# Per-tile biases from one product with a 0/1 matrix in place of a load per tile, and a reciprocal root that carries minus half the root

## The chip, the cores and the metric

The kernel runs on one core of a Trainium2 chip. The metric is device microseconds (us) of one execution, lower is better. Several executions are timed; one more is taken with the hardware profiler, and all rows below come from that one.

## The reference

Input x is 4 sequences of 1024 tokens, 128 wide. The layer is a sandwich: half a routed feed-forward network (FFN), a linear recurrent unit (LRU), half the same FFN again, each on the layer norm of x, each added to x.

```
x = x + 0.5 * ffn(layernorm(x))
x = x + lru(layernorm(x))        # xs[l] = Lambda*xs[l-1] + B x[l];  Re(C xs) + D x
x = x + 0.5 * ffn(layernorm(x))

layernorm(x) = (x - mean) / sqrt(var + 1e-5)
ffn(x): logits = x @ router_w.T + router_b             # 8 experts
        top 2 experts of a token, weights = softmax of the two logits
        expert e: h = x @ w1[e].T + b1[e]  (1024 wide);  (silu(h[:512]) * h[512:]) @ w2[e].T + b2[e]
        sum of the two outputs, weighted
```

Only the two chosen experts of a token are computed. What matters here: the first product of an expert has the bias `b1[e]`, 1024 values, which the kernel holds as 8 columns of 128 partitions for each of the 8 experts; and every layer norm needs `1/sqrt(var + eps)`.

## The kernel before, in words

Each FFN (f = 0 and f = 1) sorts its 8192 (token, expert) rows into slots by expert and computes them in 39 tiles (`NTILE`) of 256 rows (`SLOT`); every tile belongs to one expert. VectorE (DVE) routes a sequence at a time: `choose` picks the two experts, `slots` gives every row its place, GpSimd (POOL) sends the rows to DRAM with an indirect DMA (L459). From the counts `tile_table` works out which tile begins where, TensorE (PE) turns that column into a row (`tile_row_of`, L1263), and `tile_list` splits every entry into an address (`toff_i`) and an expert (`tex_i`). That is done once for f = 0 (list 0, all 39 tiles) and twice for f = 1: list 1 with the first 17 tiles (`KNOWN` = 17), which are known when three of the four sequences are routed, and list 2 with the rest, made in the background of f = 1's own tiles (`late_sequence`), because the fourth sequence is routed only then.

The tile loop is written as one program per engine; semaphores order them. For tile t:

- SyncE (SP) runs `load`: it reads the tile's address into a register (L372), issues a transposing DMA of the tile's rows (L382, into one of 4 buffers `xt_t`), a small DMA of row numbers and weights (L386, `meta`), reads the tile's expert into a register (L389) and issues a DMA from SBUF to SBUF that copies that expert's 8 bias columns into `bias[:, t % 4, :]` (L392). In 8 of the tiles (4 to 11 of f = 0, 9 to 16 of f = 1) it also issues a padding write (`pad`, L360 and L361); before the first of f = 1 it waits for `s_ends`, which DVE raises in `late_sequence` (L1124).
- PE runs `up` for four blocks j: 6 products each (L1357 to L1359), and beside them `down` of tile t - 2 (L1371 to L1379). It starts a tile when its `xt_t` has landed. In tiles 0 to 16 of f = 1 it has 4 PSUM banks for `up`, else 6.
- ScalarE (ACT) runs `gates` (Silu with the bias as operand, L603), a cast (L611), and the scaling of the result (L621). Before a tile's first gate it waits for the tile's bias DMA (`s_bias`).
- DVE runs `activate` (adds the second bias and multiplies, L1141) and `act_low` (L1147), and in the gaps background work.
- POOL sends the results to DRAM (L476). When all are there, SP loads them back (L420) and DVE adds them (L1025).

Ahead of f = 0's tiles the weights are loaded by SP into 4 staging buffers (L352, L353), split into two fp16 parts by ACT (`weight_high`, L569) and DVE (`weight_low`, L884). Experts 4 to 7 reuse the buffers, so the load of expert 7 waits for `weight_low(3)`, and PE's first tile waits for `weight_low(7)`. DVE's order there is written out by hand: `choose` of the four sequences, `weight_low(0)` to `(2)` in between, `tile_table`, `tile_list`, then `weight_low(3)` to `(7)`.

The reciprocal root (`scales`, L755 to L763) is on DVE: a bit-trick guess and three Newton steps of three instructions each, on [128, 8 or 16] values. `linked` marks an instruction for whose result the next one waits. `together` runs several such chains in turns. `scales` is called 10 times.

Of the kernel before, what the change touches and what calls it, by code (L numbers as in the profile page):

```python
# [13 lines left out]
P = 128  # L14
# [42 lines left out]
def macaron_block(nc, x, nu_log, theta_log, b_re, b_im, c_re_t, c_im_t, d_vec, gamma_log,  # L57
                  router_t, router_b, w1_t, b1_t, w2_t, b2, out):
    ctx = ExitStack()
    with ctx:  # L60
# [19 lines left out]
        guess_i = sb("guess_i", [P, 2, GT], I32)  # L80
# [17 lines left out]
        bias = sb("bias", [P, STEP, 2 * HB])  # L98
# [37 lines left out]
        entry = sb("entry", [P, 1])  # L136
        entry_i = sb("entry_i", [1, NTILE], I32)
# [3 lines left out]
        toff_i = sb("toff_i", [1, 2, NTILE], I32)  # L141
        tex_i = sb("tex_i", [1, 2, NTILE], I32)
# [3 lines left out]
        lacks = sb("lacks", [P, LATE, HALVES - 1, NE])  # L146
# [65 lines left out]
        s_b1u = sem("s_b1u")  # L212
        s_rstd = sem("s_rstd")
# [23 lines left out]
        s_bias = [sem(f"s_bias{i}") for i in range(STEP)]  # L237
# [73 lines left out]
        def list_row(n):  # L311

            return t_ps[1][0:1, SEGS:SEGS + NTILE] if n == 2 else list_ps[0:1, 0:NTILE]
# [18 lines left out]
        def _(sp):  # L332
# [22 lines left out]
            for f in range(2):  # L355
# [153 lines left out]
        def _(act_e):  # L509
# [75 lines left out]
            for g in range(BATCH):  # L585
                if g + 1 < BATCH:
                    normalise(number["ffn", 0, g + 1])
                    high_part(0, g + 1)
                    if g > 0:
                        weight_high(g - 1)  # L590
                    transposed(number["ffn", 0, g + 1])
                else:
                    second_bias()
                    for e in range(BATCH - 2, NE - 3):
                        weight_high(e)
                exp_dif(0, g)
                second_row(0, g)
            for e in range(NE - 3, NE):
                weight_high(e)

            def gates(f, t, j, n):
                act_e.wait_ge(s_up[j], n(1))
                nc.scalar.activation(gate[:, j, :], up_bank(f, t, j)[:, 0:SLOT], ACT.Silu, scale=1.0 / WS,  # L603
                                     bias=bias[:, t % STEP, j:j + 1]).then_inc(s_gate[j], 1)
# [20 lines left out]
            def tile(f, t, n, dma):  # L625

                act_e.wait_ge(s_bias[t % STEP], dma(STEP, 16))
# [16 lines left out]
            for f in range(2):  # L644
# [31 lines left out]
        def _(dve):  # L676
# [51 lines left out]
            V.tensor_scalar(tile_row[:, :], rev_f[:, 2 * NE:], float(NE * SLOT), None, ALU.mult)  # L728
# [4 lines left out]
            link(ins)  # L733

# [10 lines left out]
            def scales(n, count):  # L745
# [7 lines left out]
                r, r_i, half_i = rstd[:, of, :], rstd[:, of, :].bitcast(I32), guess_i[:, of, :]  # L753
                v, square, minus_half_v = [newton[:, i, of, :] for i in range(3)]
# [85 lines left out]
            def tile_table(n, seqs):  # L840
# [27 lines left out]
                V.tensor_scalar(entry[:, :], at_tile[:, :], float(NE), float(NOWHERE), ALU.add, ALU.min)                    .then_inc(s_entry, 1)  # L868

            def tile_list(n, f, lo, hi):  # L870
# [227 lines left out]
            weight_low(1)  # L1098
            weights_and_slots(0, 2)
# [4 lines left out]
            together(tile_list(0, 0, 0, NTILE))  # L1104
            dve.wait_ge(s_small, 16 * 10)
            V.tensor_scalar(b1g[:, :, HB:2 * HB], b1g[:, :, HB:2 * HB], WS, None, ALU.mult).then_inc(s_b1u, 1)
# [8 lines left out]
            def late_sequence():  # L1115
# [14 lines left out]
                yield from tile_list(2, 1, KNOWN, NTILE)  # L1130
# [6 lines left out]
            def activate(f, t, j, n):  # L1137
# [3 lines left out]
                V.scalar_tensor_tensor(act[:, j, :], up_bank(f, t, j)[:, SLOT:], bias[:, t % STEP, HB + j:HB + j + 1],  # L1141
# [8 lines left out]
            def tile(f, t, n, dma):  # L1150

                activate(f, t, 0, n)
# [17 lines left out]
            for f in range(2):  # L1170
                if f > 0:
# [8 lines left out]
                    for g in range(BATCH):  # L1180
# [14 lines left out]
                        if g == LATE - 1:  # L1195
                            together(tile_table(1, LATE), row_weights(1, g), slots(1, g))
                            together(tile_list(1, 1, 0, KNOWN))
# [12 lines left out]
        def _(pe):  # L1210
# [64 lines left out]
            for g in range(BATCH):  # L1275
# [3 lines left out]
                rank(0, g)  # L1279
            tile_row_of(0)  # L1280

# [102 lines left out]
            for f in range(2):  # L1384
                b = f * NTILE
                if f > 0:
# [22 lines left out]
                    tile_row_of(1)  # L1409
                else:  # L1410
                    pe.wait_ge(s_wl, 2 * NE)
                    pe.wait_ge(s_b2, 4)
                pe.wait_ge(s_tab, f + 1)

                expert = {0: expert_of(f, 0)}
                for t in range(NTILE + LAG):
                    if t < NTILE:
                        pe.wait_ge(s_xt[t % STEP], 16 * sent_before(f, t + STEP))
# [15 lines left out]
                    if f > 0 and t == LISTED:  # L1434
                        tile_row_of(2)

# [36 lines left out]
```

## Time and profile before

| | |
|---|---|
| median of 3 runs | 535.17 us (533.45, 535.17, 536.69) |
| profiled execution, its own time | 533.42 us |
| its span, first to last instruction | 531.7 us |
| mean granted TensorE clock over the span | 0.909 |
| busy share of the span: PE, DVE, ACT, POOL | 83%, 81%, 68%, 57% |
| bias loads (L392) | 78, of 4.0 KB each |

The 1.7 us between span and own time lie outside the first and the last instruction. Times in rows are us from the start of the span. A row of the timeline is: start, duration, engine, line, operation, tiles written<-read, shapes, number of instructions merged, and in brackets how long the engine was idle before it and what released it.

### The profile page before, as it was taken

The page shows a single profiled execution, that of the slowest core. Times are in us where ns is not written, and L with a number is a line of the kernel's source. Part 1 is how long each engine was busy: PE and PEld are TensorE (multiplying, and loading weights), DVE is VectorE, ACT ScalarE, POOL GpSimd, SP SyncE. Part 2 cuts the span into 40 slices and gives each one's busy share as a digit, 9 for nine tenths or more (in the row PEclk, how much of TensorE's full clock was granted, in tenths as well). Part 3 has the DMA queues.
Part 4 walks back from the last instruction along what each step waited for, and adds up shares of the span by engine and source line. Part 5 has one row for each costly group of instructions (what it writes and reads, how often), then busy time and mean ns, then how long its engine had stood idle before and what let it go on. Part 6 is the DMA issues. An engine that isn't in the chain of part 4 may idle for free.

```text
span 531.7 us, 15985 instructions
## 1 busy us (share of the span) xinstructions
PE 442.8 (83%) x4657; PEld 392.7 (74%) x4657; DVE 428.1 (81%) x1400; ACT 359.5 (68%) x805; POOL 303.0 (57%) x307
## 2 busy tenths in 40 slices
PE   6762079989999999989798984799997999999940
PEld 2652059968988999975688974598886889999940
DVE  8888969867989898859998998689986577777781
ACT  3899348866878777874416653588776688888830
POOL 1177877777777555552000677777677754554460
PEclk9555579999999999999997998799999999999985
DMA  7433744434443333337000111544345333223276
GB/s 261 158 112 109 167 86 113 103 104 85 86 81 81 73 60 52 64 80 264 2 0 2 37 50 56 92 85 88 82 108 98 87 71 76 54 57 75 48 238 237
DMA packets 94563, 50.27 MB, mean 95 GB/s; under 512 B 81902, under 2 KB 84720, under 8 KB 94484
## 3 DMA queue, kind: packets, MB, share of 16 engines
q1 hardware_dynamic: 85396, 32.31, 26.6%
q0 software_dynamic: 9088, 16.94, 11.0%
q8 instruction: 45, 0.74, 0.6%
q14 instruction: 34, 0.28, 0.2%
HBM read 17.25 MB, written 23.24 MB: 76 GB/s over the span
## 4 chain that ended last, share of the span: by engine, by line
PE 31%; DVE 21%; SPq 20%; issue 10%; DMA 8%; ACT 6%; POOL 4%; DVEq 0%; POOLq 0%; ACTq 0%
SPq L382 7%; PE bank L1357 5%; PE bank L1359 5%; PE bank L1358 5%; DMA y<-yout,meta 3%; SPq L392 3%; POOL rows L459 3%; SPq L386 3%; PE bank L1377 3%; PE bank L1378 3%; PE bank L1379 3%; SPq L389 2%; SPq L372 2%; ACT xn L521 2%; DVE wst L1141 2%
## 5 line engine op out<-in xcount | busy, mean ns | idle before, releaser
L476 POOL DMA_INDIRECT y<-yout,meta x156 | 163.9, 1051 | 103.9 <-ACT yout L621 54.2
L459 POOL DMA_INDIRECT rows<-rows,slot_i x128 | 137.0, 1071 | 111.8 <-DVE slot_i L834 72.8
L1141 DVE SCALAR_TENSOR_TENSOR wst<-bank,bias,wst 128x256 f32<-128x256 f32 x312 | 148.5, 479 | 64.7 <-ACT wst L603 62.5
L1357 PE MATMUL bank<-xt_t,w1h 128*128 128x256 f16 x624 | 172.8, 277 | 31.5 <-DVE w2l L884 15.8
L603 ACT ACTIVATE wst<-bank,bias 128x256 f32<-128x256 f32 x312 | 145.3, 473 | 55.8 <-PE bank L1359 37.3
L1358 PE MATMUL bank<-xt_t,w1h 128*128 128x256 f16 x624 | 172.5, 276 | 0.0
L1359 PE MATMUL bank<-xt_t,w1l 128*128 128x256 f16 x624 | 172.5, 276 | 0.0
L1377 PE MATMUL bank<-w2h,wst 128*128 x624 | 121.6, 219 | 1.1 <-DVE wst L1147 0.6
L1379 PE MATMUL bank<-w2h,wst 128*128 x624 | 120.0, 219 | 0.0
L1378 PE MATMUL bank<-w2l,wst 128*128 x624 | 120.0, 219 | 0.0
L1147 DVE TENSOR_TENSOR wst<-wst 128x512 f16<-128x512 f32 x156 | 107.6, 690 | 5.2 <-ACT wst L611 4.3
L611 ACT CAST wst<-wst 128x512 f16<-128x512 f32 x156 | 95.6, 613 | 18.5 <-DVE wst L1141 14.9
L1357 PEld LDWEIGHTS bank<-xt_t,w1h 128*128 x624 | 61.9, 99 | 40.2 <-issue 35.2
L521 ACT ACTIVATE xn<-xres,shift,rstd 128x128 f32<-128x128 f32 x96 | 38.3, 482 | 48.3 <-DVE shift L763 48.3
L1359 PEld LDWEIGHTS bank<-xt_t,w1l 128*128 x624 | 62.0, 99 | 8.1
L1377 PEld LDWEIGHTS bank<-w2h,wst 128*128 128x128 f16 x624 | 60.9, 98 | 7.3 <-issue 4.4
L1358 PEld LDWEIGHTS bank<-xt_t,w1h 128*128 x624 | 62.0, 99 | 4.4
L1378 PEld LDWEIGHTS bank<-w2l,wst 128*128 128x128 f16 x624 | 60.9, 98 | 2.3
L1379 PEld LDWEIGHTS bank<-w2h,wst 128*128 128x128 f16 x624 | 61.0, 98 | 0.0
L621 ACT ACTIVATE yout<-bank,meta 128x128 f32<-128x128 f32 x156 | 48.4, 363 | 2.8 <-PE bank L1379 2.5
L1234 PEld LDWEIGHTS bank<-rwt,xnt 128*128 128x128 f32 x128 | 22.1, 268 | 1.7 <-issue 1.6
L1234 PE MATMUL bank<-rwt,xnt 128*128 128x8 f32 x128 | 22.4, 312 | 1.0 <-ACT xnt L535 1.0
(216 smaller groups left out, 501.9 us busy)
## 6 DMA issues: line engine op xcount, KB each, us to landing
wst<-in_w_t SPq DMA_DIRECT2D x8, 512.0 KB, 5.3
yin<-y SPq DMA_DIRECT2D x8, 512.0 KB, 5.9
y<-yout,meta POOLq DMA_INDIRECT x156
rows<-padrow SPq DMA_DIRECT2D x18, 130.0 KB
xres<-in_x SPq DMA_DIRECT2D x8, 256.0 KB, 5.1
wst<-in_w_t SPq DMA_DIRECT2D x8, 256.0 KB, 6.1
rows<-rows,slot_i POOLq DMA_INDIRECT x128, 2.4
wst<-y SPq DMA_DIRECT2D x4, 512.0 KB, 6.1
```

Source lines behind the costliest of these rows:

```text
L459: pool.indirect_dma_start(out=rows_dram[f], out_offset=bass.IndirectOffsetOnAxis(ap=slot_i[:, k, f, g, t:t + 1], axis=0), in_=rows[:, k, g ...
L476: pool.indirect_dma_start(out=y_dram[f], out_offset=bass.IndirectOffsetOnAxis(ap=meta_i[:, t % METAS, r, 0:1], axis=0), in_=yout[:, t % OU ...
L603: nc.scalar.activation(gate[:, j, :], up_bank(f, t, j)[:, 0:SLOT], ACT.Silu, scale=1.0 / WS, bias=bias[:, t % STEP, j:j + 1]).then_inc(s_g ...
L611: nc.scalar.copy(acth[:, t % BUFS, 2 * half:2 * half + 2, :], act[:, 2 * half:2 * half + 2, :]).then_inc(s_acth[half], 1)
L1141: V.scalar_tensor_tensor(act[:, j, :], up_bank(f, t, j)[:, SLOT:], bias[:, t % STEP, HB + j:HB + j + 1], gate[:, j, :], ALU.add, ALU.mult) ...
L1147: V.tensor_tensor(actl[:, t % BUFS, h2, :], act[:, h2, :], acth[:, t % BUFS, h2, :], ALU.subtract).then_inc(s_actl[half], 1)
L1357: T.matmul(o, w1h[:, bass.ds(at, P)], xt_t[:, t % STEP, 0, :], start=True, stop=False)
L1358: T.matmul(o, w1h[:, bass.ds(at, P)], xt_t[:, t % STEP, 1, :], start=False, stop=False)
L1359: ins = T.matmul(o, w1l[:, bass.ds(at, P)], xt_t[:, t % STEP, 0, :], start=False, stop=True)
L1377: T.matmul(o, acth[:, t % BUFS, c, rs], w2h[:, bass.ds(at, P)], start=False, stop=False)
L1378: T.matmul(o, acth[:, t % BUFS, c, rs], w2l[:, bass.ds(at, P)], start=False, stop=False)
L1379: ins = T.matmul(o, actl[:, t % BUFS, c, rs], w2h[:, bass.ds(at, P)], start=False, stop=(c == HB - 1 and r == 1))
```

## The change

Two parts. First, the biases of all tiles of a list are made at once: `b1g` is transposed once to [64, 128] (PE `bias_rows`, ACT copies it to `b1t`); the list product now gives the row of entries on 64 partitions (one for each pair of expert and block) instead of one; DVE compares them into a 0/1 matrix `chosen` [64, 8 blocks x tiles]; PE multiplies `b1t` with it (`tile_biases`), and the result [128, 8 x tiles] is copied to SBUF as `bias[:, block, tile]`, by ACT for lists 0 and 1, by DVE in tile 14 for list 2. SP's expert read, bias DMA and the wait in front of it go, as does ACT's wait per tile. New waits: PE, ACT and DVE wait for `s_bias` before tile 0 of each FFN and before tile 17 of f = 1. The scaling of `b1g` by DVE moves from behind `tile_list` to behind `weight_low(1)`, with its wait for the ten small loads (`s_small`), and SP's wait for it (`s_b1u`) goes.

Second, the Newton steps carry r and -v*r/2 together: two links a step instead of three, the guess in one instruction: 12 instructions with 9 links where there were 14 with 12.

```diff
@@ SP, load
-                    expert = sp.value_load(tex_i[0:1, f, t:t + 1], min_val=0, max_val=NE - 1)
-                    wait(sp, s_act[HB - 1], n(1 - STEP))
-                    sp.dma_start(bias[:, t % STEP, :].unsqueeze(1), b1g[:, bass.ds(expert, 1), :])\
-                        .then_inc(s_bias[t % STEP], 16)
...
-                sp.wait_ge(s_b1u, 1)
@@ ACT
+            act_e.wait_ge(s_b1t, 1)
+            nc.scalar.copy(b1t[0:SEGS, :], y_ps[0][0:SEGS, 0:P]).then_inc(s_b1c, 1)
             for e in range(NE - 3, NE):
                 weight_high(e)
+            def list_biases(n):
+                lo, hi = list_of[n]
+                act_e.wait_ge(s_btab, n + 1)
+                nc.scalar.copy(bias[:, :, lo:hi], bias_of(n)).then_inc(s_bias, 1)
...
-                act_e.wait_ge(s_bias[t % STEP], dma(STEP, 16))
+                if f > 0 and t == KNOWN:
+                    act_e.wait_ge(s_bias, 3)
...
                 table_for(ACT.Silu, 1 + 2 * f)
+                list_biases(f)
+                act_e.wait_ge(s_bias, f + 1)
                 if f > 0:
                     normalise(number["ffn", 1, LATE])
@@ DVE, at the start
+            V.tensor_scalar(row_i[:, 0:1], rev_i[:, 2 * NE:], NE.bit_length() - 1, None, ALU.logical_shift_right)
+            link(V.tensor_scalar(row_i[:, 1:2], rev_i[:, 2 * NE:], NE - 1, None, ALU.bitwise_and))
+            V.tensor_copy(expert_at[:, :], row_i[0:SEGS, 0:1])
+            V.tensor_copy(of_row[:, :], row_i[0:SEGS, 1:2])
+            V.tensor_scalar(of_block[:, :], rev_f[0:SEGS, 0:NE], -1.0, float(NE), ALU.mult, ALU.add)
...
+            link(V.tensor_scalar(of_block[:, :], of_block[:, :], of_row[:, :], None, ALU.is_equal))
@@ DVE, scales
                 yield from linked(V.tensor_scalar(v, seen_of[:, :, :, 1], EPS, None, ALU.add))
-                V.tensor_scalar(minus_half_v, v, -0.5, None, ALU.mult)
-                yield from linked(V.tensor_scalar(half_i, v.bitcast(I32), 1, None, ALU.logical_shift_right))
-                yield from linked(V.tensor_scalar(r_i, half_i, -1.0, float(0x5f3759df), ALU.mult, ALU.add))
-                for _ in range(3):
-                    yield from linked(V.tensor_tensor(square, r, r, ALU.mult))
-                    yield from linked(V.tensor_tensor(square, square, minus_half_v, ALU.mult))
-                    yield from linked(V.scalar_tensor_tensor(r, square, 1.5, r, ALU.add, ALU.mult))
+                yield from linked(V.tensor_scalar(r_i, v.bitcast(I32), -0.5, float(0x5f3759df), ALU.mult, ALU.add))
+                yield from linked(V.scalar_tensor_tensor(minus_half_root, v, -0.5, r, ALU.mult, ALU.mult))
+                for step in range(3):
+                    yield from linked(V.tensor_tensor(product, minus_half_root, r, ALU.mult))
+                    ins = V.scalar_tensor_tensor(r, product, 1.5, r, ALU.add, ALU.mult)
+                    if step < 2:
+                        ins = V.scalar_tensor_tensor(minus_half_root, product, 1.5, minus_half_root, ALU.add, ALU.mult)
+                    yield from linked(ins)
@@ DVE, tile_list
-                V.tensor_scalar(tex_i[:, f, lo:hi], entry_i[:, lo:hi], NE - 1, None, ALU.bitwise_and)
+                ins = V.tensor_scalar(tex_i[:, f, lo:hi], entry_i[:, lo:hi], NE - 1, None, ALU.bitwise_and)
                 V.tensor_scalar(toff_i[:, f, lo:hi], entry_i[:, lo:hi], NE.bit_length() - 1, None,
                                 ALU.logical_shift_right).then_inc(s_tab, 1)
+                yield from linked(ins)
+                yield from linked(V.tensor_scalar(of_expert[:, lo:hi], tex_i[:, f, lo:hi], expert_at[:, :], None,
+                                                  ALU.is_equal))
+                V.tensor_tensor(chosen[:, :, lo:hi], of_expert[:, lo:hi].unsqueeze(1).to_broadcast([SEGS, 2 * HB, hi - lo]),
+                                of_block[:, :].unsqueeze(2).to_broadcast([SEGS, 2 * HB, hi - lo]), ALU.mult)\
+                    .then_inc(s_chosen, 1)
@@ DVE, order at the start, and its tiles
             weight_low(1)
+            dve.wait_ge(s_small, 16 * 10)
+            V.tensor_scalar(b1g[:, :, HB:2 * HB], b1g[:, :, HB:2 * HB], WS, None, ALU.mult).then_inc(s_b1u, 1)
             weights_and_slots(0, 2)
...
+                if f > 0 and t == LISTED + 4:
+                    dve.wait_ge(s_btab, 3)
+                    V.tensor_copy(bias[:, :, KNOWN:], bias_of(2)).then_inc(s_bias, 1)
@@ PE
-                T.matmul(list_row(n), entry[:, :], ident[:, 0:NTILE], start=True, stop=True).then_inc(s_listed, 1)
+                T.matmul(list_row(n), ones32[:, :], entry[:, :], start=True, stop=True).then_inc(s_listed, 1)
+            def bias_rows():
+                pe.wait_ge(s_b1u, 1)
+                T.transpose(y_ps[0][0:SEGS, 0:P], b1g[:, :, :].rearrange("p e j -> p (e j)"), ident[:, :])\
+                    .then_inc(s_b1t, 1)
+            def tile_biases(n):
+                lo, hi = list_of[n]
+                pe.wait_ge(s_chosen, n + 1)
+                if n == 0:
+                    pe.wait_ge(s_b1c, 1)
+                T.matmul(bias_of(n), b1t[0:SEGS, :], chosen[:, :, lo:hi], start=True, stop=True).then_inc(s_btab, 1)
...
                 rank(0, g)
+                if g == 2:
+                    bias_rows()
             tile_row_of(0)
+            tile_biases(0)
...
+                pe.wait_ge(s_bias, f + 1)
...
+                    if f > 0 and t == LISTED + 2:
+                        tile_biases(2)
```

Smaller: `entry` becomes a diagonal [128, 39] in place of a column, `lacks` becomes fp16, `tex_i` and `toff_i` stand on 64 partitions.

## Rows read from the trace of the kernel before

**Rows 1.** The page's chain that ended last, shares of the span by engine.
```profile
PE 31%; DVE 21%; SPq 20%; issue 10%; DMA 8%; ACT 6%; POOL 4%; DVEq 0%; POOLq 0%; ACTq 0%
```

**Rows 2.** Waits, whole span: who waited for whom, total, times, longest.
```profile
ACT wst L603 <- DMA bias<-b1g: 15.0, 18, 2.2
...
PE bank L1357 <- DMA xt_t<-rows: 13.0, 10, 4.8
```

**Rows 3.** Windows of L1357 (8 a tile): stretch, length, busy PE and PEld (count), clock.
```profile
77.70:229.58 151.88, 78.55 (x288) 28.10 (x288) 1.00 0.40 82
184.80:225.50 40.70, 21.80 (x80) 7.81 (x81) 1.00 0.32 59
376.92:434.54 57.62, 26.23 (x96) 9.35 (x97) 1.00 0.43 95
```

**Rows 4.** Chain in order of time, SP's sequencer in one tile of f = 0.
```profile
64.42 1.24 SPq L382
...
66.34 0.28 SPq L389
...
67.56 0.32 SPq L372
...
68.28 1.22 SPq L382
```

**Rows 5.** Timeline of SP, f = 1, tiles 9 to 11.
```profile
375.81 0.38 SPq L361 DMA_DIRECT2D rows<-padrow  x1
376.89 1.23 SPq L382 DMA_TRANSPOSE xt_t<-rows  x1
...
381.84 1.22 SPq L382 DMA_TRANSPOSE xt_t<-rows  x1
```

**Rows 6.** Waits of SP's queue, whole span.
```profile
SPq L360 <- DVE pad_i L1124: 2.9, 1, 2.9
```

**Rows 7.** Timeline of PE: the first products of f = 1's tiles 0 and 10.
```profile
334.96 0.39 PE L1357 MATMUL bank<-xt_t,w1h 128*128 128x256 f16 x1 [4.79 <-DMA xt_t<-rows]
...
381.73 0.28 PE L1357 MATMUL bank<-xt_t,w1h 128*128 128x256 f16 x1 [0.57 <-DMA xt_t<-rows]
```

**Rows 8.** Timeline of PE and DVE, routing of the fourth sequence, f = 0.
```profile
39.34 3.56 PE L1234 MATMUL bank<-rwt,xnt 128*128 128x8 f32 x16
...
40.82 0.69 DVE L884 SCALAR_TENSOR_TENSOR w2l<-wst,w2h 128x512 f16<-128x512 f32 x1
...
43.98 0.22 DVE L789 TENSOR_TENSOR lg<-bank,rbb 128x64 f32<-128x64 f32 x1
```

**Rows 9.** Timeline of DVE, ACT and PE, just before f = 0's first tile.
```profile
66.35 0.69 DVE L884 SCALAR_TENSOR_TENSOR w2l<-wst,w2h 128x512 f16<-128x512 f32 x1
...
66.82 0.20 ACT L553 ACTIVATE unused<-ones 128x1 f32<-128x1 f32 x1
...
67.73 0.39 PE L1357 MATMUL bank<-xt_t,w1h 128*128 128x256 f16 x1 [15.77 <-DVE w2l L884]
```

**Rows 10.** Timeline of DVE and PE: instructions like the added ones.
```profile
297.58 0.42 DVE L1044 TENSOR_TENSOR wst<-wst 128x256 f32<-128x256 f32 x1
...
291.49 3.72 PE L1309 MATMUL bank<-xnt,bt_pow 128*128 128x256 f32 x16 [0.78 <-ACT xnt L535]
```

**Rows 11.** Timeline of DVE: first and last of the 14 instructions of `scales`.
```profile
6.67 0.17 DVE L755 TENSOR_SCALAR newton<-mv 128x8 f32<-128x8 f32 x1
...
9.17 0.17 DVE L763 SCALAR_TENSOR_TENSOR shift<-mv,rstd 128x8 f32<-128x8 f32 x1
```

**Rows 12.** Timeline of ACT: first gate of f = 0's last tile.
```profile
231.69 0.47 ACT L603 ACTIVATE wst<-bank,bias 128x256 f32<-128x256 f32 x1 [1.04 <-DMA bias<-b1g]
```

**Rows 13.** Windows: length, busy PE PEld DVE ACT POOL (count), PE clock, DMA share, GB/s.
```profile
67.70:77.70 10.00, 8.41 (x48) 5.99 (x49) 5.64 (x22) 4.30 (x10) 7.56 (x9) 0.71 0.38 80
...
240.00:280.00 40.00, 35.04 (x230) 27.48 (x228) 37.70 (x154) 13.51 (x34) 2.42 (x3) 1.00 0.22 81
...
375.00:391.00 16.00, 15.07 (x178) 13.11 (x175) 15.32 (x55) 10.80 (x28) 11.16 (x12) 1.00 0.39 98
```

More of the change, by code:

```diff
@@ L79, in macaron_block @@
         newton = sb("newton", [P, 3, 2, GT])
-        guess_i = sb("guess_i", [P, 2, GT], I32)
         rstd = sb("rstd", [P, 2, GT])
@@ L97, in macaron_block @@
         b1g = sb("b1g", [P, NE, 2 * HB])
-        bias = sb("bias", [P, STEP, 2 * HB])
+        b1t = sb("b1t", [P, P])
+        bias = sb("bias", [P, 2 * HB, NTILE])
         b2p = sb("b2p", [P, NE * P], FP16)
@@ L135, in macaron_block @@
         tile_row = sb("tile_row", [P, 1])
-        entry = sb("entry", [P, 1])
-        entry_i = sb("entry_i", [1, NTILE], I32)
+        entry = sb("entry", [P, NTILE])
+        entry_i = sb("entry_i", [SEGS, NTILE], I32)
+        of_expert = sb("of_expert", [SEGS, NTILE])
+        of_block = sb("of_block", [SEGS, 2 * HB])
+        expert_at = sb("expert_at", [SEGS, 1])
+        row_i = sb("row_i", [P, 2], I32)
+        of_row = sb("of_row", [SEGS, 1])
+        chosen = sb("chosen", [SEGS, 2 * HB, NTILE])
         ones32 = sb("ones32", [P, SEGS])
@@ L140, in macaron_block @@
         unused = sb("unused", [P, 4])
-        toff_i = sb("toff_i", [1, 2, NTILE], I32)
-        tex_i = sb("tex_i", [1, 2, NTILE], I32)
+        toff_i = sb("toff_i", [SEGS, 2, NTILE], I32)
+        tex_i = sb("tex_i", [SEGS, 2, NTILE], I32)
         pad_i = sb("pad_i", [P, 2, NE], I32)
@@ L145, in macaron_block @@
         needed = sb("needed", [P, LATE, NE])
-        lacks = sb("lacks", [P, LATE, HALVES - 1, NE])
+        lacks = sb("lacks", [P, LATE, HALVES - 1, NE], FP16)
         lacking = sb("lacking", [P, LATE, HALVES - 1])
@@ L212, in macaron_block @@
         s_b1u = sem("s_b1u")
+        s_b1t = sem("s_b1t")
+        s_b1c = sem("s_b1c")
+        s_chosen = sem("s_chosen")
+        s_btab = sem("s_btab")
+        s_bias = sem("s_bias")
         s_rstd = sem("s_rstd")
@@ L236, in macaron_block @@
         s_meta = [sem(f"s_meta{i}") for i in range(STEP)]
-        s_bias = [sem(f"s_bias{i}") for i in range(STEP)]
         s_up = [sem(f"s_up{j}") for j in range(HB)]
@@ L311, in list_row, with bias_of @@
         def list_row(n):
-            return t_ps[1][0:1, SEGS:SEGS + NTILE] if n == 2 else list_ps[0:1, 0:NTILE]
+            return t_ps[1][0:SEGS, SEGS:SEGS + NTILE] if n == 2 else list_ps[0:SEGS, 0:NTILE]
+        def bias_of(n):
+            lo, hi = list_of[n]
+            at = (t_ps[1] if n == 2 else list_ps)[:, P:P + 2 * HB * (hi - lo)]
+            return at.rearrange("p (j t) -> p j t", j=2 * HB)
+        list_of = [(0, NTILE), (0, KNOWN), (KNOWN, NTILE)]
         def wait(eng, semaphore, value):
@@ L603, in gates @@
                 nc.scalar.activation(gate[:, j, :], up_bank(f, t, j)[:, 0:SLOT], ACT.Silu, scale=1.0 / WS,
-                                     bias=bias[:, t % STEP, j:j + 1]).then_inc(s_gate[j], 1)
+                                     bias=bias[:, j, t:t + 1]).then_inc(s_gate[j], 1)
             def act_high(t, half, n):
@@ L751, in scales @@
                 seen_of = mv[:, n % 4:n % 4 + count, :, :]
-                r, r_i, half_i = rstd[:, of, :], rstd[:, of, :].bitcast(I32), guess_i[:, of, :]
-                v, square, minus_half_v = [newton[:, i, of, :] for i in range(3)]
+                r, r_i = rstd[:, of, :], rstd[:, of, :].bitcast(I32)
+                v, minus_half_root, product = [newton[:, i, of, :] for i in range(3)]
                 yield from linked(V.tensor_scalar(v, seen_of[:, :, :, 1], EPS, None, ALU.add))
-                V.tensor_scalar(minus_half_v, v, -0.5, None, ALU.mult)
-                yield from linked(V.tensor_scalar(half_i, v.bitcast(I32), 1, None, ALU.logical_shift_right))
-                yield from linked(V.tensor_scalar(r_i, half_i, -1.0, float(0x5f3759df), ALU.mult, ALU.add))
-                for _ in range(3):
-                    yield from linked(V.tensor_tensor(square, r, r, ALU.mult))
-                    yield from linked(V.tensor_tensor(square, square, minus_half_v, ALU.mult))
-                    yield from linked(V.scalar_tensor_tensor(r, square, 1.5, r, ALU.add, ALU.mult))
+                yield from linked(V.tensor_scalar(r_i, v.bitcast(I32), -0.5, float(0x5f3759df), ALU.mult, ALU.add))
[6 more added lines that the diff above has]
+                    yield from linked(ins)
                 V.scalar_tensor_tensor(shift[:, of, :], seen_of[:, :, :, 0], -1.0, r, ALU.mult, ALU.mult)\
@@ L1103, in _ @@
             weight_low(2)
-            together(tile_list(0, 0, 0, NTILE))
-            dve.wait_ge(s_small, 16 * 10)
-            V.tensor_scalar(b1g[:, :, HB:2 * HB], b1g[:, :, HB:2 * HB], WS, None, ALU.mult).then_inc(s_b1u, 1)
+            together(tile_list(0, 0))
             dve.wait_ge(s_b2, 3)
@@ L1129, in late_sequence @@
                 yield 99
-                yield from tile_list(2, 1, KNOWN, NTILE)
+                yield from tile_list(2, 1)
             def background(work, budget):
@@ L1140, in activate @@
                 dve.wait_ge(s_gate[j], n(1))
-                V.scalar_tensor_tensor(act[:, j, :], up_bank(f, t, j)[:, SLOT:], bias[:, t % STEP, HB + j:HB + j + 1],
+                V.scalar_tensor_tensor(act[:, j, :], up_bank(f, t, j)[:, SLOT:], bias[:, HB + j, t:t + 1],
                                        gate[:, j, :], ALU.add, ALU.mult).then_inc(s_act[j], 1)
@@ L1150, in tile @@
             def tile(f, t, n, dma):
+                if f > 0 and t == LISTED + 4:
+                    dve.wait_ge(s_btab, 3)
+                    V.tensor_copy(bias[:, :, KNOWN:], bias_of(2)).then_inc(s_bias, 1)
+                if t == 0 or f > 0 and t == KNOWN:
+                    dve.wait_ge(s_bias, 1 if f == 0 else 2 if t == 0 else 3)
                 activate(f, t, 0, n)
@@ L1196, in _ @@
                             together(tile_table(1, LATE), row_weights(1, g), slots(1, g))
-                            together(tile_list(1, 1, 0, KNOWN))
+                            together(tile_list(1, 1))
                 if f > 0:
@@ L1409, in _ @@
                     tile_row_of(1)
+                    tile_biases(1)
                 else:
@@ L1417, in _ @@
                     if t < NTILE:
+                        if f > 0 and t == KNOWN:
+                            pe.wait_ge(s_bias, 3)
                         pe.wait_ge(s_xt[t % STEP], 16 * sent_before(f, t + STEP))
```

9 lines of the change are left out of this document (6 added, 3 removed).

## The prediction

> **What bounds the kernel now.** I read the page's chain first. PE has 31% of it, and SP's queue 20% [rows 1], more than an engine that only issues DMAs should have. The view of waits then says who suffers: PE's tiles waited 13.0 us for `xt_t`, in 10 places, and ACT's gates 15.0 us for the bias DMA, in 18 [rows 2]. Next the windows of L1357, of which each tile has 8, so that a count gives tiles. In a quiet stretch 80 instructions, 10 tiles, take 40.70 us: 4.07 us a tile, products back to back, which is PE's own pace. Tiles 2 to 37 of f = 0 (288 instructions) take 151.88 us, where 36 x 4.07 = 146.5: 5.4 us too much. Tiles 9 to 20 of f = 1 (96) take 57.62, where 12 x 4.07 = 48.8: 8.8 us too much [rows 3]. These are where SP issues padding writes. So the loops are PE's except where SP is late, and 14.2 us hang there.
>
> SP's own period shows why. From one transposing DMA to the next it needs 64.42 to 68.28, 3.86 us [rows 4], just under 4.07; with a padding write 376.89 to 381.84, 4.95 us [rows 5], well over. Eight such tiles lose 8 x 0.9 = 7 us of lead in each FFN. In f = 0 SP has some lead to eat, in f = 1 hardly any.
>
> **The change, part by part.**
>
> *SP.* From the expert read to the next tile's address read is 66.34 to 67.56, 1.22 us [rows 4]: register load, bias DMA, the wait in front of it. All of it goes, 78 times. SP's period becomes 3.86 - 1.22 = 2.64, and 4.95 - 1.22 = 3.73 with padding, both under 4.07. SP then runs ahead until it waits for a free `xt_t`, and PE sets the pace. Gain in f = 0: the 5.4, of which I take 5.3. In f = 1 three pieces stay. SP stands 2.9 us for `s_ends` before the first padding write [rows 6], because DVE raises it, and that doesn't move; tile 10's DMA is issued 1.08 us behind that write, at 376.89 [rows 5], and PE gets it at 381.73, 4.84 later [rows 7]. So this period stays 381.73 - 376.92 = 4.81, 0.74 too long. The list product behind tile 10 costs 0.3, and the new `tile_biases(2)` behind tile 12 another 0.3: 256 columns of fp32 take 3.72/8 = 0.47 [rows 10], 176 columns 0.32. Left: 8.8 - 0.7 - 0.3 - 0.3 = 7.4 (rounded). Bounds for both loops: 14.2 - 0.3 if nothing stays, and 13.0 - 4.8 - 0.6 = 7.6 [rows 2, 7] if only the waits that the trace names for `xt_t` go (4.8 is tile 0's load, which stays). I take 12.7.
>
> Here the Trainium skill speaks against the change. The trace has ACT waiting 15.0 us for these small loads [rows 2]. The page "DMA: Bandwidth & Descriptors", section "Rules for kernel authors", says to issue a DMA early and wait for it late, since its fixed cost then overlaps. By that rule 78 loads, each issued tiles ahead, would be hidden, and their removal would be worth nothing (rival 2 has that time). The trace agrees with it only while SP keeps its lead.
>
> *Tail of f = 0.* ACT's first gate of the last tile waited 1.04 us for its bias [rows 12], and the scaling of results, the stores and the loads back follow ACT. Between 0 and 1.04; I take 0.7, as ACT has little slack behind it.
>
> *PE's queue at the start.* `bias_rows` stands in front of the fourth sequence's logits and waits for DVE's scaling of `b1g`, now behind `weight_low(1)`, which ends at 41.51; with the scaling 41.6. Before, these 16 products began at 39.34 and took 3.56 [rows 8]. Now: 41.6, a transpose of 128 columns (0.3, more than one of those products at 0.22), 3.56: 45.5. DVE began `choose` at 43.98 [rows 8], so it comes about 1.5 later, and I take 1.4 for what the first root saves. Nothing hides it: the later `weight_low(3)` frees the buffer for expert 7's load, and `weight_low(7)` releases PE's first tile. The ten small loads cost DVE nothing there unless they land after 41.5; the same wait on ACT shows no idle time near that moment.
>
> *DVE's list 0.* Added: a linked compare (0.2) and `chosen`, 312 columns; 256 took 0.42 [rows 10], so about 0.5. Less the scaling moved away: +0.55, ahead of `weight_low(3)`, so in full.
>
> *The copy before tile 0.* ACT now copies [128, 312] behind its table load, which ends at 67.02 [rows 9]. A 128x256 instruction took 0.47 [rows 12], so 67.5, while DVE releases PE at 66.35 + 0.69 = 67.04 [rows 9]. PE's register load follows either: +0.45. With a quicker copy 0.3, with a full 0.6. Sum of the start: 1.4 + 0.55 + 0.45 = +2.4, bounds 0.5 (if DVE was not the bound there) to 3.0.
>
> *The head of DVE's program.* Six small instructions and two links, 0.4 to 0.7 at 0.2 a link; the first `scales` returns 0.54. Taken as nothing together.
>
> *The root.* From the first to the last start is 9.17 - 6.67 = 2.50 us, 0.2 a link [rows 11]. Three links go, and two instructions come between linked ones (estimate 0.08 each, as they wait for nothing new): 9 x 0.2 + 2 x 0.08 = 1.96, so -0.54 a call, where it stands alone on DVE's path. Between 240 and 280 DVE is busy 37.70 of 40 us [rows 13] with three such calls in a row: -1.6. Calls run in turns with other chains, or behind PE's products, give 0. The last call ahead of f = 1's tiles gives 0.5, which list 1's added 0.6 (`of_expert`, `chosen` of 136 columns) takes back: +0.1. Bounds: -0.8 to -2.3.
>
> *Bias chain of f = 1, tile 0.* Compare, product, copy: some 0.2 + 0.3 + 0.5 + 0.4 and hops, 2 us, beside the 4.79 that PE waits for its first rows anyway [rows 7]. Hidden; without that cover it would cost its 2 us. List 2 has over a tile of slack. The fp16 `lacks` and the diagonal `entry` cost under 0.1.
>
> **Sum**, against the profiled execution's own 533.42: -5.3 - 7.4 - 0.7 + 2.4 - 1.6 + 0.1 = -12.5, so 520.9. The median of the runs shown, 535.17, is 1.75 above that execution; halfway between, I predict **522**.
>
> **Rivals.**
>
> 1. *SP's lateness goes, but DVE takes its place in f = 1.* DVE is busy 15.32 of 16 us from 375 to 391 [rows 13], with the background list work among the gates. If PE can't run ahead of it, tiles 10 to 12 gain nothing and those behind start from there: about half of 7.4 lost, 526. Against it: with 4 banks a gate has a whole tile of time, and PE names no wait for DVE there. Chance 0.16.
> 2. *The loads were hidden, or what is late is the transposed rows' landing and not their issue.* Then the loops keep their 14.2, and start and root remain: 533.4 + 2.4 - 1.6 = 534, on the median's scale 535. For it: 4.84 us from issue to use, when padding writes share the DMA engines. Against: in tiles issued in time PE never waits. That the edit doesn't shorten SP's loop belongs here. Chance 0.09.
> 3. *Slower: PE stands in its own queue for list 2.* Behind tile 12 PE waits for `chosen`, while DVE makes it in the background between gates that need PE. If DVE gets to it late, each tile of lateness costs at least 4.07. It decides once it eats 12.5, some three tiles. Four such tiles would give 521 + 16.3 = 537. Against: list 2's entries were ready over a tile before. Chance 0.05.
>
> The PE clock can move any of these a little: in the first 10 us of tiles the granted clock averaged 0.71 of 2.4 GHz [rows 13], so it was 1.2 GHz for 5.8 of them, after PE had stood idle 15.77 us [rows 9]. Two or three us more of the lower level cost half of that.
>
> **How the numbers follow.** Chances: forecast 0.70, rivals 0.16, 0.09, 0.05. The forecast's own bounds, on the own-time scale: best -13.9 - 1.0 + 0.5 - 2.3 = -16.7, 516.7; worst -7.6 + 3.0 - 0.8 = -5.4, 528. Not all ends come together; with rival 1 inside, the range is **517.5 to 529**, which leaves out rivals 2 and 3 and a little of the rest, 0.18. A measurement of this kernel tells about 0.5%, 2.7 us. Faster: forecast and rival 1, less a little, 0.86. Same: rival 2, 0.09. Slower: 0.05.
>
> **What would show it.** Right: no L389 or L392 left, SP's transposes 2.6 us apart until it is three tiles ahead and then 4.07; PE's waits for `xt_t` near 5.4 us (tile 0 and tile 10 of f = 1); tiles 2 to 37 of f = 0 in 147 us and tiles 9 to 20 of f = 1 in 50; PE's first tile near 70.1, with DVE's fourth `choose` near 45.4; `scales` in 1.96. Wrong: PE waiting for DVE or for `s_bias` in f = 1's tiles 10 to 17, or gaps for `xt_t` of the old size with SP far ahead.

## The result, and the profile after

| | before | after |
|---|---|---|
| median, us | 534.31 (531.54 to 536.69, 4 runs) | 520.76 (520.11 to 521.95, 4 runs) |
| ratio, 95% interval | | 0.975 (0.9714 to 0.9785) |
| profiled execution: own time, span | 533.42, 531.7 | 520.11, 518.4 |
| mean granted clock | 0.909 | 0.916 |

The page's chain by engine, against [rows 1]: SP's queue falls from 20% to nothing, PE takes its place.

```profile
PE 59%; DVE 23%; ACT 6%; DMA 5%; issue 4%; SPq 0%; POOL 0%; DVEq 0%; ACTq 0%; POOLq 0%
```

The waits that name the rows or the biases, whole span (total, times, longest). PE's 13.0 us for `xt_t` in 10 places [rows 2] are 3.6 in 2. The 12.4 is PE's one wait before f = 0, which ended with DVE before and ends with ACT's copy now.

```profile
PE bank L1416 <- ACT bias L619: 12.4, 1, 12.4
...
ACT bias L619 <- PE bank L1319: 3.6, 1, 3.6
PE bank L1416 <- DMA xt_t<-rows: 3.6, 2, 3.1
```

Windows of L1416, which was L1357, for tiles 2 to 37 of f = 0, ten quiet tiles, and tiles 9 to 20 of f = 1, against [rows 3]. From tile 2 on, f = 0 now runs at 4.07 us a tile. f = 1 doesn't quite: 12 x 4.07 is 48.8.

```profile
78.80:225.37 146.57, 78.50 (x288) 28.13 (x288) 1.00 0.36 81
184.66:225.37 40.71, 21.81 (x80) 7.82 (x81) 1.00 0.23 51
369.41:420.87 51.46, 26.19 (x96) 9.37 (x97) 1.00 0.53 105
```

SP's transposing DMAs, timeline, without padding writes (first three rows, f = 0) and with them (f = 1), against [rows 4, 5]: 2.58 apart where they were 3.86, and 3.71 and 3.66 where it was 4.95.

```profile
64.48 1.21 SPq L400 DMA_TRANSPOSE xt_t<-rows  x1
65.88 0.42 SPq L404 DMA_DIRECT2D meta<-rows  x1
67.06 1.21 SPq L400 DMA_TRANSPOSE xt_t<-rows  x1
...
369.47 1.22 SPq L400 DMA_TRANSPOSE xt_t<-rows  x1
...
372.11 0.37 SPq L379 DMA_DIRECT2D rows<-padrow  x1
373.18 1.21 SPq L400 DMA_TRANSPOSE xt_t<-rows  x1
...
376.84 1.21 SPq L400 DMA_TRANSPOSE xt_t<-rows  x1
```

SP runs ahead now. Its own queue waits 58.3 us, in 44 places, for PE to be done with an `xt_t` buffer; in the kernel before this wait did not occur. In f = 1 it reaches the wait for `s_ends` earlier and stands there 10.4 us instead of 2.9 [rows 6].

```profile
SPq L400 <- PE bank L1418: 58.3, 44, 3.3
...
SPq L378 <- DVE pad_i L1162: 10.4, 1, 10.4
```

The start, timeline of PE, DVE and ACT, against [rows 8, 9]. PE was idle for 2.14 us in front of `bias_rows`, DVE then waited 1.29 for the logits, and ACT's copy of the biases ends last, at 68.42, just behind DVE's last weights at 68.34.

```profile
41.05 0.42 PE L1310 MATMUL bank<-ident,b1g 128*64 128x128 f32 x1 [2.14 <-DVE b1g L1138]
41.27 3.44 PE L1277 MATMUL bank<-rwt,xnt 128*128 128x8 f32 x16
...
44.74 0.22 DVE L819 TENSOR_TENSOR lg<-bank,rbb 128x64 f32<-128x64 f32 x1 [1.29 <-PE bank L1277]
...
67.65 0.69 DVE L922 SCALAR_TENSOR_TENSOR w2l<-wst,w2h 128x512 f16<-128x512 f32 x1
...
68.02 0.40 ACT L619 COPY bias<-bank 128x312 f32<-128x312 f32 x1
...
69.35 0.39 PE L1416 MATMUL bank<-xt_t,w1h 128*128 128x256 f16 x1 [12.42 <-ACT bias L619]
```

One call of `scales`, first and last instruction, against [rows 11]: 1.97 us from start to start instead of 2.50.

```profile
239.71 0.17 DVE L784 TENSOR_SCALAR newton<-mv 128x8 f32<-128x8 f32 x1
...
241.68 0.17 DVE L793 SCALAR_TENSOR_TENSOR shift<-mv,rstd 128x8 f32<-128x8 f32 x1
```

Where the 13.3 us between the two spans come from, by the same landmarks in both profiles:

| stretch | before | after | difference | predicted |
|---|---|---|---|---|
| start to PE's first tile | 67.73 | 69.35 | +1.62 | +2.4 |
| tiles 0 and 1 of f = 0 | 9.97 | 9.45 | -0.52 | |
| tiles 2 to 37 of f = 0 | 151.88 | 146.58 | -5.31 | -5.3 |
| start of its last tile to DVE's first addition | 10.05 | 9.35 | -0.70 | -0.7 |
| from there over three roots | 37.01 | 35.33 | -1.68 | -1.6 |
| from there to `entry` of list 1 | 53.03 | 51.63 | -1.40 | 0 |
| from there to f = 1's first tile | 5.28 | 5.71 | +0.43 | +0.1 |
| tiles 0 to 8 of f = 1 | 41.96 | 42.00 | +0.04 | |
| tiles 9 to 20 of f = 1 | 57.63 | 51.48 | -6.15 | -7.4 |
| the rest | 97.14 | 97.50 | +0.36 | |

The rest is 69.22 us of tiles in both, and a tail that lay between 27.8 and 29.5 in all profiles of this study.

### The profile page after: what moved, and what is told of

Its sections match the earlier page's. It is cut to its first block, busy times and chain, and to the rows that moved or that the text cites. A ratio compares the mean times of both kernels' runs of the same rounds, so it can differ in the third digit from the quotient of the medians.

```text
span 518.4 us, 15532 instructions
## 1 busy us (share of the span) xinstructions
PE 437.7 (84%) x4664; PEld 390.6 (75%) x4664; DVE 433.0 (84%) x1393; ACT 362.6 (70%) x808; POOL 300.9 (58%) x307
## 4 chain that ended last, share of the span: by engine, by line
PE 59%; DVE 23%; ACT 6%; DMA 5%; issue 4%; SPq 0%; POOL 0%; DVEq 0%; ACTq 0%; POOLq 0%
PE bank L1416 12%; PE bank L1418 12%; PE bank L1417 12%; PE bank L1436 6%; PE bank L1437 6%; PE bank L1438 6%; DVE wst L1179 2%; DVE bn L768 2%; DVE xres L1063 2%; ACT xn L533 2%; PE bank L1387 2%; DMA y<-yout,meta 2%; PE bank L1430 1%; PE bank L1368 1%; DVE rows L804 1%
## 5 line engine op out<-in xcount | busy, mean ns | idle before, releaser
L1416 PE MATMUL bank<-xt_t,w1h 128*128 128x256 f16 x624 | 172.0, 276 | 19.4 <-ACT bias L619 12.4
L623 ACT ACTIVATE wst<-bank,bias 128x256 f32<-128x256 f32 x312 | 146.9, 474 | 47.4 <-PE bank L1418 39.0
L1416 PEld LDWEIGHTS bank<-xt_t,w1h 128*128 x624 | 61.8, 99 | 26.8 <-issue 22.4
L641 ACT ACTIVATE yout<-bank,meta 128x128 f32<-128x128 f32 x156 | 48.8, 364 | 2.7 <-PE bank L1438 2.3
L1430 PE MATMUL bank<-b2p,ones 128*128 x156 | 21.4, 219 | 0.0
L1277 PEld LDWEIGHTS bank<-rwt,xnt 128*128 128x128 f32 x128 | 20.1, 247 | 1.8 <-issue 1.5
```

Source lines behind the costliest of these rows:

```text
L1416: T.matmul(o, w1h[:, bass.ds(at, P)], xt_t[:, t % STEP, 0, :], start=True, stop=False)
```

## The experiments

**The root alone, and the biases alone.** The kernel before with the new `scales`; the changed kernel with the old one.

```diff
 # root alone: the kernel before with
...
-                    yield from linked(V.tensor_tensor(square, r, r, ALU.mult))
-                    yield from linked(V.tensor_tensor(square, square, minus_half_v, ALU.mult))
+                    yield from linked(V.tensor_tensor(product, minus_half_root, r, ALU.mult))
...
 # biases alone: the changed kernel with the lines of the other sign
```

> The kernel before with the new root alone. Theory (a shorter chain counts only where DVE sets the end): the three calls in a row behind f = 0 give 3 x 0.54 = 1.6, the first calls of the program 0.5, all others nothing: 534.3 - 2.1 = 532 us, and 1.4 less, 531, if PE's half clock at 282 to 289 goes with it. Rival (DVE's saving is taken up by waits for PE and POOL): 534. The loops keep their size under both: tiles 2 to 37 of f = 0 in 152 us, tiles 9 to 20 of f = 1 in 57.6.

> The changed kernel with the old root. Theory (the parts add up): the changed kernel's 520.8 + 2.1 = 523 us, or 524.4 if PE's half clock behind f = 0 comes back with the old root; tiles 2 to 37 of f = 0 in 146.6 us, tiles 9 to 20 of f = 1 in 51.5. Rival (the root is worth nothing): 521.

Measured: the root alone 529.25 us against 533.59, ratio 0.9922 (0.9893 to 0.9951): 4.3 us, with an interval of 2.6 to 5.7, where 2.1 to 3.5 was expected. The biases alone 526.06, ratio 0.9843 (0.979 to 0.9895): 7.5 us, and 5.3 behind the full change. So both parts gain, and within the intervals they add up; the kernel with the root alone gains more than I gave it.

Its profile says where, and that not all of it is the root. PE's first tile starts 1.20 us earlier (66.53). Of this the first call of `scales` gives 0.61. The rest goes with PE's clock: four transposes behind that call took 1.11 us in the kernel before, where the granted clock fell to half at 12.1 us, and 0.66 here, where it fell at 14.5.

```profile
12.61 1.11 PE L1221 MATMUL bank<-ident,xn 128*128 128x128 f32 x4 [0.88 <-ACT xn L521]
```

```profile
12.00 0.66 PE L1221 MATMUL bank<-ident,xn 128*128 128x128 f32 x4 [0.78 <-ACT xn L520]
```

DVE's first `choose` then starts 1.06 earlier and its fourth 1.07, so the later calls ahead of it add nothing there, though the third ends 2.3 earlier. The three calls behind f = 0 give 1.61. From the third to the fourth of those roots, DVE's stretch shrinks from 19.40 to 17.66, and most of this goes with the clock. Windows of this stretch, here of the kernel before, of the root alone, and of the next experiment, which has the new root as well (columns as in [rows 13]):

```profile
276.65:296.05 19.40, 16.61 (x107) 15.41 (x106) 16.92 (x77) 11.43 (x24) 1.14 (x2) 0.82 0.01 2
```

```profile
273.72:291.38 17.66, 14.07 (x108) 12.62 (x108) 16.46 (x74) 11.33 (x24) 0.96 (x1) 1.00 0.01 2
```

```profile
275.41:294.37 18.96, 16.70 (x106) 15.49 (x106) 16.63 (x75) 11.43 (x24) 0.96 (x1) 0.82 0.00 1
```

With the granted clock at 0.82 the new root needs 18.96, at 1.00 it needs 17.66. So 0.44 is the root, and 1.3 goes with the clock, which fell in some executions of the new root and not in others. With the old root this stretch had 0.82 in both profiles, with the new one in two of ten; whether the root makes that fall rarer is not shown. On the other side tiles 2 to 37 of f = 0 grew to 153.18, probably because SP, still loading biases, had less lead: it asked for tile 4's rows 8.7 us before PE began with them, against 9.6.

The biases alone came out 1.7 to 3.1 us above what was expected. In their profile tiles 0 and 1 took 11.16 us at a clock of 0.66, 1.7 more than in the changed kernel.

**SP's work put back without its use.** The changed kernel, with the register read, the wait and a load of the same size back in SP's loop, into a tile that nothing reads. SP also waits for its own load of two tiles earlier.

```diff
+                    expert = sp.value_load(tex_i[0:1, f, t:t + 1], min_val=0, max_val=NE - 1)
+                    wait(sp, s_act[HB - 1], n(1 - STEP))
...
+                    wait(sp, s_unread[k % 2], 16 * (k // 2))
+                    sp.dma_start(unread[:, k % 2, :].unsqueeze(1), b1g[:, bass.ds(expert, 1), :])\
+                        .then_inc(s_unread[k % 2], 16)
...
+                sp.wait_ge(s_b1u, 1)
```

> The changed kernel, with SP's expert read, the wait and a load of the same 4 KB put back into its loop, into a tile that nobody reads and nobody waits for. Theory (the time was SP's issuing): SP's period is 3.86 and 4.95 us again, tiles 2 to 37 of f = 0 take about 152 us and tiles 9 to 20 of f = 1 about 57, the whole about 532 us. Rival (the time was ACT's waiting for the small load to land): the loops stay at 146.6 and 51.5, the whole at 521.

Measured: 535.52 us, ratio 1.004 (1.0012 to 1.0069): all of the gain gone and a little more, 3.5 us above what was expected. Against the changed kernel's profile this one is 14.6 us longer: 12.2 of it are in the two loops, 0.9 in tiles 0 to 8 of f = 1, and 1.9 between the third root and list 1, where the clock was at half for some 10 us. Windows of the two loops, and the wait for the rows:

```profile
79.28:231.02 151.74, 78.57 (x288) 28.09 (x288) 1.00 0.38 81
376.72:435.23 58.51, 26.23 (x96) 9.35 (x97) 1.00 0.44 94
```

```profile
PE bank L1425 <- DMA xt_t<-rows: 9.7, 9, 2.5
```

SP's timeline in f = 0 with padding writes: the transposing DMAs are 5.01 and 5.19 apart again.

```profile
88.47 1.25 SPq L402 DMA_TRANSPOSE xt_t<-rows  x1
...
91.14 0.53 SPq L413 DMA_DIRECT2D unread<-b1g  x1
...
93.48 1.23 SPq L402 DMA_TRANSPOSE xt_t<-rows  x1
...
98.67 1.24 SPq L402 DMA_TRANSPOSE xt_t<-rows  x1
```

The loops take 151.74 against 151.88 before, and 58.51 against 57.62. No computing engine waits for these loads, and the waits that came back with them don't show in SP's queue, so what the change took away is SP's issuing. That refutes rival 2 in both forms: neither were the loads hidden, nor was the rows' landing the limit. The loads' own traffic didn't delay the rows either, as far as tile 10 of f = 1 shows: from issue to use its rows took 4.84 us with the loads [rows 5, 7] and 4.72 without (369.47 to 374.19).

**Half of it put back.** Only the register read.

```diff
+                    expert = sp.value_load(tex_i[0:1, f, t:t + 1], min_val=0, max_val=NE - 1)
```

> The changed kernel with only the expert's register read put back into SP's loop, about 0.6 us of the 1.22. Theory (SP counts only where its period passes PE's 4.07): the period is 3.2 us, hidden, and 4.3 with a padding write, so f = 0 stays at 146.6 us since eight times 0.2 are inside SP's lead, and tiles 9 to 20 of f = 1 grow by 8 x 0.23 = 1.8 to 53 at most: 521.5 to 522.5 us in all. Rival (every microsecond of SP's queue shows): 78 x 0.6 would be far more, some 5 us or over in each loop: 530. Rival (SP's issuing doesn't matter): 520.8.

Measured: 521.27 us, ratio 0.9782 (0.9727 to 0.9836); tiles 2 to 37 of f = 0 in 146.62 us, tiles 9 to 20 of f = 1 in 51.22. 78 reads cost nothing that can be told: SP's period counts only where it passes PE's. That f = 1 didn't grow at all, though SP's period with a padding write is over 4.07 again, suggests that in those tiles something else is the limit. The last experiments find it.

**The start.** First `bias_rows` moved behind the rank of the fourth sequence, then also ACT's copy of list 0 moved ahead of `weight_high(6)`.

```diff
-                if g == 2:
-                    bias_rows()
+            bias_rows()
             tile_row_of(0)
 # and the second move, ACT
             for e in range(NE - 3, NE):
+                if e == NE - 2:
+                    list_biases(0)
                 weight_high(e)
...
-                list_biases(f)
+                if f > 0:
+                    list_biases(1)
```

> The changed kernel with the transpose of the biases on PE moved behind the rank of the fourth sequence. Theory (it stood in front of the fourth sequence's logits, and DVE waited 1.29 us for them at 44.74): DVE's fourth choose starts near 43.4, weight_low(3) and what follows it 1.3 us earlier, PE's first tile near 68.1, the whole at 519.5 us. Rival (the start is set by the weights' loads alone): PE's first tile stays at 69.3, the whole at 520.8.

> The same, and ACT's copy of list 0's biases moved ahead of the split of expert 6's weights, so that it no longer stands behind the table load. Theory (both ACT and DVE released PE last, ACT at 68.42, DVE at 68.34): first tile another 0.3 us earlier, 67.8, the whole at 519.2. Rival (DVE's last weights release PE just as late): 519.5.

Measured: 520.69 us (0.9747, 0.9717 to 0.9777) and 520.36 (0.9743, 0.9715 to 0.9772), neither of which can be told from 520.76. The steps went the expected way, but half a us short: the logits start at 39.20 and 39.34 again, DVE's choose comes at 43.83 and 43.98 instead of 44.74, PE's first tile at 68.62 and 68.30 (68.1 and 67.8 were expected), and in the second it is DVE that releases it:

```profile
68.30 0.39 PE L1419 MATMUL bank<-xt_t,w1h 128*128 128x256 f16 x1 [12.10 <-DVE w2l L926]
```

The half us is the clock's. In both profiles it was at half from 12.0 and 12.3 us on instead of 14.6, the four transposes took 1.12 us instead of 0.65, and DVE's third root ended 0.47 later than in the changed kernel; without that the first move is worth 1.2. The gain that was left went elsewhere. With the first move alone, f = 0's last tile to f = 1's first took 103.25 us instead of 102.02, with the clock at half for 6.8 us ahead of list 1, and not at all there in the changed kernel's profile. With both moves, tiles 0 and 1 took 0.52 more and the stretch between the FFNs 0.46.

**What stays in f = 1.** The padding writes two tiles later, so that SP issues tile 10's and 11's rows before it waits for `s_ends`; then all three moves together.

```diff
-                    if f > 0 and t == KNOWN - NE:
+                    if f > 0 and t == KNOWN - NE + 2:
                         sp.wait_ge(s_ends, 1)
-                    first_pad = STEP if f == 0 else KNOWN - NE
+                    first_pad = STEP if f == 0 else KNOWN - NE + 2
```

> The changed kernel with the padding writes of f = 1 in tiles 11 to 18 instead of 9 to 16, so that SP issues tile 10's and 11's rows before it waits for the counts. Theory (what stays of SP's lateness in f = 1 is that wait): tile 9 to 10 takes 4.1 us instead of 4.78, tile 10 to 11 about 4.5, tiles 9 to 20 take 50.5 instead of 51.5, the whole 519.8 us. Rival (the late rows only move to the tiles with the padding writes): tiles 9 to 20 stay at 51.5, the whole at 520.8.

> The three moves together. Theory (they don't touch each other): -1.3 - 0.3 - 0.9 us, so 518.3 us; PE's first tile at 67.8, tiles 9 to 20 of f = 1 in 50.5 us. Rival (an earlier start brings SP's lead down, as in the kernel with the new root alone, where tiles 2 to 37 grew by 1.3 us): 519 to 520, with tiles 2 to 37 of f = 0 over 147 us.

Measured: 522.27 us (0.9775, 0.9745 to 0.9804) and 520.08 (0.9743, 0.9711 to 0.9774). Tiles 9 to 20 of f = 1 take 51.19 and 51.18, where 50.5 was expected: my theory fell. That the first of the two came out 2.5 us above its expected time lies in part elsewhere: its profile has 20.16 us between the fourth and the fifth root, where the changed kernel has 18.23, with the clock at half for 3.4 of them. Tile 9 to 10 shrank from 4.78 to 4.30, and tile 10 to 11 grew from 4.78 to 5.21. PE's timeline names the next in line; first the changed kernel's tile 10, then tile 11 with the later padding writes:

```profile
374.19 0.28 PE L1416 MATMUL bank<-xt_t,w1h 128*128 128x256 f16 x1 [0.55 <-DMA xt_t<-rows]
```

```profile
380.43 0.28 PE L1416 MATMUL bank<-xt_t,w1h 128*128 128x256 f16 x1 [0.55 <-DVE wst L1179]
```

The wait for the rows had let DVE catch up. Without it PE waits just as long for DVE's `activate`: rival 1's mechanism, at a smaller price than it was given. In `all_three` the first tile came at 67.85, as expected (67.8), and tiles 2 to 37 of f = 0 stayed at 146.58, so SP's lead holds. The whole is 1.8 above the 518.3 expected: 0.9 of that is the fallen theory for f = 1, and the clock between the third and the fourth root was 0.82 here.

**DVE's background work spread thinner.** A budget of 6 in place of 8, with PE's steps of the fourth sequence two and three tiles later; on the later padding writes alone, and on the three moves.

```diff
-RANKED, LISTED = 5, 10
+RANKED, LISTED = 7, 13
-                    background(late, 8)
+                    background(late, 6)
-                if f > 0 and t == LISTED + 4:
+                if f > 0 and t == LISTED + 3:
```

> The kernel with the later padding writes, and DVE's background work on the fourth sequence of f = 1 spread thinner: a budget of 6 in place of 8 beside each pair of gates, so PE's rank moves from behind tile 5 to behind tile 7, its list product from behind tile 10 to 13, the product of the biases from 12 to 15, and DVE's copy from tile 14 to 16. Theory (with SP in time, the next limit of f = 1's tiles 3 to 12 is DVE's background work, for which PE waits 1.2 us at the rank and 0.55 us at tile 11): from the first product of tile 3 to that of tile 21, now 77.7 us or 4.4 more than 18 x 4.07, falls to 75.5, the whole by 2 us to 520. Rival (what stays is PE's own added products and the padding writes' traffic): 77.7 stays. Rival on the other side (rows and list of the fourth sequence come too late for tile 17): a wait of PE at tile 17 of some us, 523 or over.

> The same spreading on top of the three moves together. Theory: 520.1 - 2 = 518 us, first tile at 67.8, tiles 3 to 20 of f = 1 in 75.5 us. Rival (spreading is worth nothing): 520. Rival (too late for tile 17): 521 or over.

Measured: 518.49 us (0.9706, 0.9673 to 0.9739) and 518.14 (0.9693, 0.966 to 0.9725), where 520 and 518 were expected. Windows of L1416 from tile 3 to tile 21 of f = 1, the changed kernel and then the thinner background:

```profile
343.19:420.87 77.68, 39.27 (x144) 14.08 (x145) 1.00 0.44 92
```

```profile
343.18:418.37 75.19, 39.28 (x144) 14.07 (x145) 1.00 0.39 90
```

75.2 where 75.5 was expected, in both kernels. The later padding writes alone have 77.46, so 2.2 of this is the thinner background. Tiles 9 to 20 take 49.81, and what is left of their excess sits behind two tiles: 0.34 behind tile 13, where the list product is, and 0.60 behind tile 15, where the biases' product is. The rank's 1.23 us wait behind tile 5 has gone too. The second kernel has the lowest median of the study, 16.5 us below the kernel before in its own comparison. That it beats the changed kernel is likely, though the intervals still touch; that it beats the first of the two is not shown. Its first tile starts 1.5 us earlier, at 67.74, but tiles 0 and 1 then took 11.16 us at a clock of 0.65 instead of 9.45 at 0.83:

```profile
67.74:78.90 11.16, 9.33 (x48) 6.34 (x49) 6.11 (x24) 4.84 (x10) 8.41 (x10) 0.65 0.42 104
```

## Why the prediction was right, and where it was not

522 was predicted and 520.76 measured, inside the range, on the side of "faster". The mechanism is shown, not only its sum: the loops were late because of SP's issuing.

- *SP's period and f = 0.* -5.3 predicted, -5.31 measured, and 146.57 us where 147 was to be seen. The period is 2.58 for 2.64 and 3.71 for 3.73. `sp_load_back` takes it back and `sp_read_back` shows that the period counts only above PE's 4.07.
- *f = 1.* -7.4 predicted, -6.15 measured. Tile 9 to 10 was right (4.81 predicted, 4.78 measured). The list product was taken at 0.3 and lengthens PE's tile by 0.34; `tile_biases(2)` was taken at 0.3 and lengthens it by 0.60, as the thinner background shows them alone. I had scaled the price down from products that stand in a row; this one, by itself between PE's tiles, cost twice that. The rest, about 1 us in tiles 10 to 12, goes when DVE's background work is spread, though the changed kernel's trace names no wait for DVE there. I had it as a rival of 0.16 and all or nothing; it came true in a small size beside the forecast. (The 1.7 us that tiles 9 to 20 win in the last two kernels, 51.48 - 49.81, hold this 1 us and 0.71 of tile 9, which was predicted to stay.)
- *The tail of f = 0.* -0.7 and -0.70. But the kernel with the root alone, whose biases are still loaded, has 9.47 instead of 10.05 in this stretch, with no such wait of ACT: the wait depended on SP's lead at the last tile, and I count the agreement for little.
- *The start.* +2.4 predicted, +1.62 measured. The biases' part was close: alone it moved the first tile by 2.75, where 1.5, 0.55, 0.45 and half a us for the head of DVE's program make 3.0. `bias_rows` alone is worth 1.2, the copy 0.3. One reading was wrong and did little harm: the 16 instructions of the logits are 8 products of two instructions each, not 16 products; the transpose put the logits 0.22 us behind its own start where 0.3 was taken. That the head and the first root cancel held: in `rows_late`, with the transposes as slow as before, DVE's first `choose` starts at 18.91 as in the kernel before. What no term held is the clock: the four transposes ran in 0.65 us instead of 1.11, 0.46 of luck. It is also in the 1.1 to 1.2 that the root seems to be worth at the start.
- *The root.* 1.97 us for 1.96, and -1.68 for -1.6 over three calls in a row. The calls in turns with other chains save 0.44 in one stretch and lose it again before list 1 (15.85 us from the fifth root to `entry`, 15.32 before), so nothing, as predicted. The 1.40 measured there goes with PE's clock, which no term held: `all_three`, with the new root and the clock at 0.82 behind the third root, takes 53.03 us for it, as the kernel before does.
- *List 1.* +0.1 predicted, +0.43 measured: from `entry` to the addresses the product over 64 columns and the wider `entry` take 0.27 more, and the first rows took 3.72 us from issue to use instead of 3.53. `chosen` comes behind the addresses and cost SP nothing, and the last root was not on SP's path: it started 5.3 us behind `entry`.
- *The hidden bias chain of f = 1.* Right: PE's wait before tile 0 ends with `xt_t`, 3.08 us.

So 522 is in part luck. Three pieces that go with the clock and were in no term, 0.46 at the start, 0.52 in tiles 0 and 1 (0.83 against 0.71) and the 1.40, make 2.4 of the 13.3. Without them the spans would differ by 10.9 where 12.5 was forecast, mostly for f = 1's 1.25.

The rule of the Trainium skill that stood against the change, "DMA: Bandwidth & Descriptors", section "Rules for kernel authors", that a DMA issued early and waited for late hides its fixed cost, held for the waiting and not for the time. With the load back and no one waiting for it the kernel took 535.52 us: a load's completion can be hidden, its issue on a queue that sets the pace was 0.53 us and the register read in front of it some 0.6, which nothing hid where SP's period passed 4.07.

## What to carry to other kernels

An engine that only issues DMAs has a period per tile like any other, and it is worth comparing with that of the busiest engine. In this kernel 78 register reads cost nothing that can be told, and a register read and a 4 KB load in each tile, with nobody waiting for it, cost 12 us in the two loops once SP's period with a padding write was 5 us against PE's 4.07. When such a limit goes, the wait that covered the next one shows up as a wait for another engine of the same size, so a move that gains nothing is worth a second look at who is named now. Background work of an engine with little idle time is best spread as thin as its due time allows; that was worth 2.2 us here in f = 1's tiles 3 to 20, where the moves at the start gained nothing that could be told.

## What the runs showed of the hardware that was not expected

The granted clock between the two FFNs differs from profile to profile of kernels that are alike there. From the third to the fourth root it is 1.00 after the change, with the root alone, with the first move and with both kernels of the thinner background. It is 0.82 in the kernel before, with the biases alone, with SP's load back and with the three moves. At 0.82, half clock for 6.8 us, the stretch takes 1.3 to 1.4 us longer, here in the changed kernel and with the three moves:

```profile
270.06:287.61 17.55, 13.95 (x106) 12.49 (x106) 16.49 (x75) 11.34 (x24) 0.96 (x1) 1.00 0.01 1
```

```profile
268.94:287.86 18.92, 16.65 (x106) 15.46 (x106) 16.56 (x75) 11.44 (x24) 0.96 (x1) 0.82 0.01 1
```

In the other three profiles it is 0.90, half clock for 3.4 us, and the stretch takes 17.50 to 17.55: that cost nothing.

Tiles 0 and 1 differ in the same way: 9.45 us at a mean of 0.83, so at 1.2 GHz for a third of it, and 11.16 at 0.65, so at 1.2 GHz for 70% of it. They took from 9.14 to 11.16 in the profiles of this study, and not in the order of their starts: the earliest first tile (66.53, the root alone) has the 9.14, and the latest (70.48, the biases alone) an 11.16. So single profiles of this kernel differ by some 2 us where the code is the same, and moves of 1 us at the start could be seen in their steps but not in the medians.
